# Projections cut into two halves, and a state update on 64 of 128 channels, in an eight-core attention layer

## The chip, the cores and the metric

One Trainium2 chip, eight cores (two dies of four). Each core runs the same program on its own 512 query tokens of one of two batch rows, with a window of up to 2048 keys. The time is the device time in microseconds (us) of the slowest core. Before the change it is 431.58 us, the median of three runs (430.72 to 434.52).

## The reference

The reference is one transformer layer: an attention with two halves, a projection, layer norms, and a gated feed-forward part. What the change touches is the attention:

```python
qk = x @ W_attn
q, k = jnp.split(qk, 2, axis=-1)          # 16 heads of 16 channels
scores = jnp.einsum('bhtd,bhsd->bhts', q, k) * scale
attn = jax.nn.softmax(jnp.where(causal, scores, NEG_INF), axis=-1)
y = jnp.einsum('bhts,bhsd->bhtd', attn, v)
e = v[:, :, 1:, :] - y[:, :, :-1, :]
k2 = _heads(x[:, :-1, :] @ W_k2, H)
qa = -jax.nn.leaky_relu(-q2 * scale, negative_slope=LEAKY_SLOPE)
ka = jax.nn.sigmoid(MA_K * (k2 * scale))
w = jnp.tril(jnp.einsum('bhtd,bhsd->bhts', qa, ka))
y2 = jnp.einsum('bhts,bhsd->bhtd', w, e)  # linear attention: a running state
```

Since the second attention has no softmax, its past is a state: for every head the sum over tokens of ka (16 channels) times e (16 channels).

## The kernel before

**Stretches, groups, units.** The 2048 tokens of the window are four blocks of 512, n = 0 to 3; the last one is the core's own and is handled as two halves of 256, so there are five stretches. In each stretch the 16 heads are done in four groups of four heads, so there are 20 groups, q = 0 to 19 (groups 0 to 3 are block 0, 4 to 7 block 1, 8 to 11 block 2, 12 to 19 the core's own block). A group goes through its keys in units of 128 keys (256 keys for the own block's halves): 4 units in a group of block 0, 8 in block 1, 12 in block 2, then 7 and 8. The last four units of a group in blocks 1 and 2, and all four in block 0, lie on the diagonal: their scores are narrower (512, 384, 256, 128 queries) and have to be masked.

**One unit.** TensorE writes the scores of two heads (L972, into `s_ps`, half 0), multiplies the probabilities of the unit before the last by the values (L989, into `o_ps`), and writes the scores of the other two heads (half 1). ScalarE takes the exponential of each half (L555, into `probs`). On the diagonal VectorE then masks the probabilities (L760), and TensorE waits for this mask before it multiplies by the values two units later. `LAG = 2` is this distance.

**Steps.** All other work is cut into steps, which a table written by hand puts into units. `schedule()` is that table: `add(q, [(u, name, args)])` puts a step into unit u counted from the start of group q. Every engine runs through the same table in the same order and does its own part of each step: TensorE does the matrix products of a unit's steps behind the unit's scores; ScalarE does its part behind the unit's two exponentials; VectorE does its part of a unit's steps **ahead of the masks of that unit**, and copies `o_ps` out of PSUM (L751) in unit 2 of the next group ahead of that unit's steps. The steps are:

- L (n, 0 to 2): the layer norm of block n on VectorE in three parts: statistics (L175, L179), the inverse root (12 small operations, L186 to L192), the scaling (L637). X (n, k): transposes of the result (L1034) and a copy by ScalarE (L573).
- S (n, s): the projections of block n to q and k, four of them with s = 0 to 3 (odd s is q here, as `K, Q = 0, 1` says). Each is two matrix products of 128x512 in f32 (L1044), one for each half of the 256 input channels. ScalarE copies the sum out as f16 (L580), VectorE writes the rest (L663) and takes the largest value (L645); for the q of block 3 it also does L658 and L660. SyncE stores the parts and loads them back as stacks.
- F (n, c): the same for k2 (L1052, two token tiles of 128x256, two products each), then an exponential by ScalarE (L593), one addition by GpSimd (L481). R (n, i): the reciprocal (L905, VectorE) and a product by GpSimd (L493), which give ka. B (n): a bound from the largest values (L1057, L684 to L691), from which every engine decides at the start of a block whether a slower path is needed; it isn't here.
- T (q): transposes of group q's output (L1062), its division by the row sums (L767 to L775), and e on GpSimd (L502), which needs the values of the next token, loaded from DRAM (`v_next`).
- G (q), M (q): the state update of group q, `ka` times e (L1071), four products in G, three or one in M, and VectorE's sum into `state` (`run`, L781, L783). K, V, A, Y, P, E, N, U, D, Z belong to the own block and the feed-forward part.

PSUM has two banks for the steps (`aux_ps`), taken in turns by `bank_of`.

## Time and profile before

| | |
|---|---|
| median of three runs | 431.58 us |
| the profiled execution | 435.24 us, of which its slowest core spans 433.3 us |
| spans of the eight cores | 425.0 to 433.3 us |
| TensorE busy on the slowest core | 386.0 us (89%) |
| ScalarE busy | 303.5 us (70%) |
| VectorE busy | 226.3 us (52%) |
| GpSimd busy | 60.8 us (14%) |

The profile is that of the slowest core, core 4. In it a matrix product in f32 shows as two records of the same line, one of f16 as one; "x8" on line 1071 is four products. A record's length holds the way through the array too, so what a matrix product takes from its engine is read from the start of one row to the start of the next. "idle before" is the time that an engine stood still ahead of an instruction, with what ended the wait.

### The profile page before, as it was taken

How to read it: one execution, taken by the hardware profiler on the slowest of the kernel's cores; microseconds unless marked ns; L12 is line 12 of the kernel's file. 1: busy time of each engine (PE TensorE's matmuls, PEld its weight loads, DVE VectorE, ACT ScalarE, POOL GpSimd, SP SyncE). 2: the span in 40 equal slices, each digit the busy share in tenths (PEclk: the TensorE clock that was granted, in tenths of full speed). 3: DMA queues.
4: the chain of work that ended last, by engine and by line, in shares of the span. 5: the costliest groups of instructions: out<-in, count | busy, mean ns of one | idle time of the engine just before them, and what ended most of it. 6: DMA issues, size and time to landing. Idle time of an engine off the chain costs nothing.

```text
span 433.3 us, 8980 instructions; the slowest of 8 cores (425.0 to 433.3 us)
## 1 busy us (share of the span) xinstructions
PE 386.0 (89%) x3490; PEld 168.7 (39%) x3490; DVE 226.3 (52%) x597; ACT 303.5 (70%) x372; POOL 60.8 (14%) x74
## 2 busy tenths in 40 slices
PE   7777999798989989899998989999999997997982
PEld 2333344222325323233332234554455543545452
DVE  3566376586562496443554223323326687754645
ACT  1136467769776898778989899889886895492041
POOL 6004022220102031000410011010000012100010
PEclk9788899989999999999999999999999998999998
DMA  6678324302180002303303262420100000000000
GB/s 152 112 223 205 113 68 130 88 2 73 44 226 14 13 26 75 104 7 85 86 2 110 80 154 74 129 45 6 40 8 2 8 2 8 2 26 2 0 2 28
DMA packets 35557, 27.85 MB, mean 64 GB/s; under 512 B 10913, under 2 KB 34722, under 8 KB 35490
## 3 DMA queue, kind: packets, MB, share of 16 engines
q1 hardware_dynamic: 35506, 27.19, 23.3%
q8 instruction: 30, 0.49, 0.5%
q14 instruction: 21, 0.17, 0.2%
HBM read 16.69 MB, written 10.49 MB: 63 GB/s over the span
## 4 chain that ended last, share of the span: by engine, by line
PE 65%; ACT 12%; DVE 12%; issue 9%; DMA 2%; DVEq 0%; ACTq 0%; SPq 0%
PE o_ps L989 22%; PE s_ps L972 14%; ACT probs L555 9%; PE aux_ps L1044 8%; PE aux_ps L1052 4%; PE aux_ps L1071 4%; PE s_ps L1184 2%; PE aux_ps L1062 2%; DMA x_block<-in_x 2%; PE aux_ps L1117 2%; PE aux_ps L1126 1%; DVE e_padded L868 1%; PE aux_ps L1094 1%; DVE probs L760 1%; PE aux_ps L1099 1%
## 5 line engine op out<-in xcount | busy, mean ns | idle before, releaser
L555 ACT ACTIVATE probs<-s_ps 128x1024 f32<-128x1024 f32 (+3 forms) x312 | 272.3, 929 | 45.1 <-PE s_ps L972 43.1
L989 PE MATMUL o_ps<-probs,v_and_one 128*32 128x256 f32 (+3 forms) x1728 | 152.0, 449 | 4.0 <-DVE probs L760 2.6
L972 PE MATMUL s_ps<-q_stack,k_stack 52*128 52x256 f16 (+3 forms) x864 | 112.2, 308 | 13.6 <-ACT probs L555 12.4
L972 PEld LDWEIGHTS s_ps<-q_stack,k_stack 52*128 52x128 f16 x864 | 33.1, 93 | 137.6 <-ACT probs L555 96.8
L760 DVE TENSOR_TENSOR probs<-probs,causal 128x256 f32<-128x256 f32 x128 | 54.5, 462 | 24.9 <-ACT probs L555 24.4
L989 PEld LDWEIGHTS o_ps<-probs,v_and_one 128*32 128x32 f32 x1728 | 41.1, 109 | 46.8 <-issue 32.3
L502 POOL TENSOR_TENSOR e_padded<-v_next,y_padded 128x256 f32<-128x256 f32 (+1 forms) x20 | 12.9, 643 | 197.8 <-DVE y_padded L775 181.9
L1044 PE MATMUL aux_ps<-xn_t,w_all 128*128 128x512 f32 x64 | 36.3, 699 | 0.5 <-ACT xn_t L573 0.5
L580 ACT ACTIVATE parts_sb<-aux_ps,part_scale 128x512 f16<-128x512 f32 x16 | 11.0, 688 | 21.2 <-PE aux_ps L1044 21.2
L663 DVE SCALAR_TENSOR_TENSOR parts_sb<-aux_ps,part_scale,parts_sb 128x512 f16<-128x512 f32 x16 | 12.0, 750 | 26.4 <-ACT parts_sb L580 26.2
L905 DVE RECIPROCAL ka_exp<-ka_exp 128x256 f32<-128x256 f32 x12 | 20.3, 1725 | 4.5 <-issue 4.5
L493 POOL TENSOR_SCALAR ka_tokens<-ka_exp,valid 128x256 f32<-128x256 f32 x16 | 14.9, 934 | 49.2 <-DVE ka_exp L905 29.9
L751 DVE COPY o_t<-o_ps 128x512 f32<-128x512 f32 (+1 forms) x20 | 11.6, 578 | 15.3 <-PE o_ps L989 11.3
L1071 PE MATMUL aux_ps<-e_padded,ka_tokens 128*128 128x64 f32 x128 | 18.4, 282 | 0.0
L1044 PEld LDWEIGHTS aux_ps<-xn_t,w_all 128*128 128x128 f32 x64 | 12.4, 214 | 14.1 <-issue 12.5
L1071 PEld LDWEIGHTS aux_ps<-e_padded,ka_tokens 128*128 128x128 f32 x128 | 15.9, 191 | 3.6 <-issue 3.2
L1052 PE MATMUL aux_ps<-w_all,xn_t 128*128 128x256 f32 x64 | 17.2, 418 | 0.0
L918 DVE SCALAR_TENSOR_TENSOR local_products<-aux_ps,qa_unscale,before 128x512 f32<-128x512 f32 x16 | 12.0, 748 | 9.9 <-PE aux_ps L1085 9.6
L481 POOL TENSOR_SCALAR ka_exp<-ka_exp 128x512 f32<-128x512 f32 x6 | 9.2, 1534 | 53.4 <-ACT ka_exp L593 53.4
L1062 PE MATMUL aux_ps<-ident_f,o_t 128*128 128x128 f32 x64 | 11.2, 287 | 5.4 <-DVE o_t L751 5.4
L597 ACT CAST x1n_t_hi<-aux_ps 128x512 f16<-128x512 f32 x2 | 1.2, 582 | 20.7 <-PE aux_ps L1109 20.7
L767 DVE TENSOR_SCALAR inv_sum<-aux_ps 128x16 f32<-128x16 f32 (+1 forms) x20 | 3.4, 168 | 20.7 <-PE aux_ps L1062 20.5
(130 smaller groups left out, 335.2 us busy)
## 6 DMA issues: line engine op xcount, KB each, us to landing
parts_dram<-parts_sb SPq DMA_DIRECT2D x20, 256.0 KB, 2.2
k_stack<-parts_dram SPq DMA_DIRECT2D x16, 192.0 KB, 3.5
q_stack<-parts_dram SPq DMA_DIRECT2D x16, 192.0 KB, 3.7
parts_dram<-parts_sb SPq DMA_DIRECT2D x20, 128.0 KB, 1.9
...
```

The source lines that it names most:

```text
L493: nc.gpsimd.tensor_scalar(kan[:, n % 2, i], kex[:, i], valid[:, tile:tile + 1], None, ALU.mult).then_inc(kan_ready, 1)
L502: nc.gpsimd.tensor_tensor(e[:, 0:k, :, 0:D], vnext[:, q % 2, 0:k].rearrange("p i (j d) -> p i j d", d=D), y[:, 0:k, :, 0:D], ALU.subtract) ...
L555: nc.scalar.activation(pr[:, unit % PRING, half, :, t0:t1], s_ps[:, 2 * half:2 * half + 2, t0:t1], ACT.Exp, scale=exp_scale).then_inc(prob ...
L663: last = nc.vector.scalar_tensor_tensor(hi_lo[:, s, 1], src, scale, hi_lo[:, s, 0], ALU.mult, ALU.subtract).then_inc(lo_ready, 1)
L760: nc.vector.tensor_tensor(tile, tile, causal[:].unsqueeze(1).to_broadcast([P, 2, P]), ALU.min).then_inc(masked, 1)
L905: nc.vector.reciprocal(kex[:, i], kex[:, i]).then_inc(inverse_ready, 1)
L972: last = nc.tensor.matmul(s_ps[:, 2 * half + odd, at + t0:at + LEN[q]], ks[of, pair, chunk * P:(chunk + 1) * P], qs[of, pair, OFF[q] + t0: ...
L989: last = nc.tensor.matmul(o_ps[PAD * j:PAD * (j + 1), q % 2, t0:LEN[q]], va[:, chunk, v0:v0 + PAD], pr[:, unit % PRING, j // 2, j % 2, at ...
L1044: last = nc.tensor.matmul(bank, w[:, k, c0:c0 + P], xt[:, k], start=(k == 0), stop=(k == KT - 1))
L1052: last = nc.tensor.matmul(bank[:, i * C:(i + 1) * C], xt[:, k, tok], w[:, k, 0:C], start=(k == 0), stop=(k == KT - 1))
L1062: last = nc.tensor.transpose(bank[:, i * P:(i + 1) * P], ot[:, i * P:(i + 1) * P], idf[:])
L1071: last = nc.tensor.matmul(bank[:, r * CG:(r + 1) * CG], kan[:, n % 2, c0 + c, m * P:(m + 1) * P], e[:, c, :, 0:D], start=(c == 0), stop=(c ...
```

## The change

Two things change.

**S and F in two halves.** For blocks 1 to 3 (the second to the fourth) the first matrix product of a projection (or the first token tile of F) becomes a step of its own, `s` or `f`, in an earlier unit; `S` and `F` do the second one, and what ScalarE and VectorE do stays with `S` and `F`. `s` and `f` have no copy of their own and write into the bank of their S or F. In the table the steps spread over more units, and others move with them: F of block n + 1 goes from the groups of block n into the first units of block n + 1's own groups (for block 3: it stays in group 10), and R, L, X and B move as the diff shows.

**The state update on 64 channels.** A group's four heads own 64 channels of k2. Before, G and M loaded the 128 channels of two groups as weights and summed all of them; now they load 64, put the result into 64 of the 128 partitions by `tile_position`, and VectorE adds 64 partitions. GpSimd clears `run` once at the start.

```diff
-    add(0, [(0, "X", (1, 0)), (1, "X", (1, 1)), (2, "S", (1, 0)), (3, "S", (1, 1)), (4, "S", (1, 2)), (5, "S", (1, 3)),
-            (6, "F", (1, 0)), (8, "F", (1, 1)), (9, "B", (1,))])
+    add(0, [(0, "X", (1, 0)), (1, "X", (1, 1))])
+    add(0, [(2 + 2 * i + k, "sS"[k], (1, i)) for i in range(4) for k in range(2)] + [(10, "B", (1,))])
     q = NG
-    add(q, [(u, "R", (1, u)) for u in range(TPB)])
-    add(q + 1, [(u, "L", (2, u)) for u in range(3)] + [(3 + k, "X", (2, k)) for k in range(KT)])
-    add(q + 2, [(s, "S", (2, s)) for s in range(4)])
-    add(q + 3, [(0, "F", (2, 0)), (1, "F", (2, 1)), (2, "B", (2,))])
+    add(q, [(0, "f", (1, 0)), (1, "F", (1, 0)), (2, "f", (1, 1)), (4, "F", (1, 1))] + [(4 + i, "R", (1, i)) for i in range(TPB)])
+    add(q + 1, [(i, "L", (2, i)) for i in range(3)] + [(4, "X", (2, 0)), (5, "X", (2, 1)), (7, "s", (2, 0))])
+    add(q + 2, [(0, "S", (2, 0)), (1, "s", (2, 1)), (2, "S", (2, 1)), (4, "s", (2, 2)), (5, "S", (2, 2)), (7, "s", (2, 3))])
+    add(q + 3, [(0, "S", (2, 3)), (4, "B", (2,))])
     q = 2 * NG
-    add(q, [(0, "R", (2, 0)), (1, "R", (2, 1)), (2, "R", (2, 2)), (7, "R", (2, 3))])
-    add(q, [(4, "L", (3, 0)), (5, "L", (3, 1)), (6, "L", (3, 2)), (8, "X", (3, 0)), (9, "X", (3, 1))])
-    add(q + 1, [(0, "S", (3, 0)), (1, "S", (3, 1)), (4, "S", (3, 2)), (5, "S", (3, 3))])
-    add(q + 2, [(0, "F", (3, 0)), (1, "F", (3, 1)), (2, "B", (3,))] + [(4 + u, "R", (3, u)) for u in range(TPB)])
+    add(q, [(0, "f", (2, 0)), (1, "F", (2, 0)), (2, "f", (2, 1)), (4, "F", (2, 1))] + [(4 + i, "R", (2, i)) for i in range(TPB)])
+    add(q, [(8, "L", (3, 0)), (9, "L", (3, 1)), (10, "L", (3, 2)), (11, "X", (3, 0))])
+    add(q + 1, [(0, "X", (3, 1)), (1, "s", (3, 0)), (2, "S", (3, 0)), (4, "s", (3, 1)), (5, "S", (3, 1)), (7, "s", (3, 2)), (8, "S", (3, 2)), (9, "s", (3, 3)), (10, "S", (3, 3))])
+    add(q + 2, [(0, "f", (3, 0)), (1, "F", (3, 0)), (2, "f", (3, 1)), (4, "F", (3, 1)), (5, "B", (3,))] + [(7 + u, "R", (3, u)) for u in range(TPB)])
...
-                                last = nc.tensor.matmul(bank[:, r * CG:(r + 1) * CG], kan[:, n % 2, c0 + c, m * P:(m + 1) * P], e[:, c, :, 0:D],
-                                                        start=(c == 0), stop=(c == chunks - 1))
+                                last = nc.tensor.matmul(bank[half_of(q), r * CG:(r + 1) * CG], kan[:, n % 2, c0 + c, q % NG * CG:(q % NG + 1) * CG], e[:, c, :, 0:D],
+                                                        start=(c == 0), stop=(c == chunks - 1), tile_position=(0, q % 2 * CG), skip_group_check=True)
```

Line numbers of the changed kernel are 7 to 19 higher than those of before (masks L767, splits L670 and L665, reciprocals L913). What moves is seen at three places. The first is VectorE at the end of group 9 and the start of group 10, before: both steps of q (L658 to L645) are done and the state's sum follows, and only then come eight masks, those of the four diagonal units of group 9.

```order
L658 TENSOR_SCALAR q_leak<-aux_ps 128x512
L660 SCALAR_TENSOR_TENSOR qa_t<-aux_ps,q_leak 128x512
L663 SCALAR_TENSOR_TENSOR parts_sb<-aux_ps,part_scale,parts_sb 128x512
L645 TENSOR_REDUCE peak<-parts_sb 128x1
L674 TENSOR_TENSOR peak_so_far<-peak_so_far,peak 128x4
L679 TENSOR_TENSOR peak_prod<-peak_so_far 128x2
L783 TENSOR_TENSOR state<-state,aux_ps 128x64
L760 TENSOR_TENSOR probs<-probs,causal 128x2x128 x8
L751 COPY o_t<-o_ps 128x512
```

Now, at the same place:

```order
L790 TENSOR_TENSOR state<-state,aux_ps 64x64
L670 SCALAR_TENSOR_TENSOR parts_sb<-aux_ps,part_scale,parts_sb 128x512
L652 TENSOR_REDUCE peak<-parts_sb 128x1
L767 TENSOR_TENSOR probs<-probs,causal 128x2x128 x4
L665 TENSOR_SCALAR q_leak<-aux_ps 128x512
L667 SCALAR_TENSOR_TENSOR qa_t<-aux_ps,q_leak 128x512
L670 SCALAR_TENSOR_TENSOR parts_sb<-aux_ps,part_scale,parts_sb 128x512
L652 TENSOR_REDUCE peak<-parts_sb 128x1
L681 TENSOR_TENSOR peak_so_far<-peak_so_far,peak 128x4
L686 TENSOR_TENSOR peak_prod<-peak_so_far 128x2
L767 TENSOR_TENSOR probs<-probs,causal 128x2x128 x4
L758 COPY o_t<-o_ps 128x512
```

The q step of unit 10 and its six operations stand ahead of the masks of units 10 and 11. The second place is VectorE from the start of block 1 (group 4), before: four reciprocals (steps R) around the copy of group 3's output.

```order
L948 UNCONDITIONAL_BRANCH
L905 RECIPROCAL ka_exp<-ka_exp 128x256 x2
L781 COPY state<-aux_ps 128x64
L751 COPY o_t<-o_ps 128x512
L905 RECIPROCAL ka_exp<-ka_exp 128x256 x2
L767 TENSOR_SCALAR inv_sum<-aux_ps 128x16
L769 RECIPROCAL inv_sum<-inv_sum 128x16
L775 TENSOR_TENSOR y_padded<-aux_ps,inv_sum 128x16x16
L760 TENSOR_TENSOR probs<-probs,causal 128x2x128 x2
```

Now, from the copy of group 3's output on:

```order
L758 COPY o_t<-o_ps 128x512
L774 TENSOR_SCALAR inv_sum<-aux_ps 128x16
L776 RECIPROCAL inv_sum<-inv_sum 128x16
L782 TENSOR_TENSOR y_padded<-aux_ps,inv_sum 128x16x16
L913 RECIPROCAL ka_exp<-ka_exp 128x256
L767 TENSOR_TENSOR probs<-probs,causal 128x2x128 x2
L913 RECIPROCAL ka_exp<-ka_exp 128x256
L788 COPY state<-aux_ps 64x64
L767 TENSOR_TENSOR probs<-probs,causal 128x2x128 x2
L913 RECIPROCAL ka_exp<-ka_exp 128x256
L767 TENSOR_TENSOR probs<-probs,causal 128x2x128 x2
L913 RECIPROCAL ka_exp<-ka_exp 128x256
```

The copy no longer stands behind reciprocals, and each of the four diagonal units of group 4 has one reciprocal ahead of its masks. The third place is TensorE in group 0, units 2 and 3, before:

```order
L989 MATMUL o_ps<-probs,v_and_one 32x512 x4
L972 MATMUL s_ps<-q_stack,k_stack 128x256 x2
L1044 MATMUL aux_ps<-xn_t,w_all 128x512 x2
L972 MATMUL s_ps<-q_stack,k_stack 128x128 x2
L989 MATMUL o_ps<-probs,v_and_one 32x384 x4
```

Now:

```order
L997 MATMUL o_ps<-probs,v_and_one 32x512 x4
L980 MATMUL s_ps<-q_stack,k_stack 128x256 x2
L1038 MATMUL aux_ps<-xn_t,w_all 128x512
L980 MATMUL s_ps<-q_stack,k_stack 128x128 x2
L997 MATMUL o_ps<-probs,v_and_one 32x384 x4
```

One product of the projection is left in this unit; its other one comes a unit later.

## Rows read from the trace of the kernel before

**Rows 1.** Windows, blocks 0 to 2: length, busy PE PEld DVE ACT POOL, clock, DMA, GB/s.
```profile
35.80:76.80 41.00, 37.44 (x249) 15.40 (x248) 24.54 (x58) 27.38 (x42) 8.82 (x9) 0.92 0.45 123
76.80:149.80 73.00, 66.53 (x487) 24.16 (x486) 40.70 (x98) 55.88 (x71) 11.71 (x12) 0.98 0.24 66
149.80:248.90 99.10, 92.07 (x679) 29.59 (x678) 50.23 (x106) 88.19 (x108) 14.30 (x15) 1.00 0.22 64
```

**Rows 2.** Timeline of TensorE, group 9, units 5 to 8: start us, us, instruction.
```profile
186.87 0.39 PE L972 MATMUL s_ps<-q_stack,k_stack 52*128 52x512 f16 x2
187.19 1.07 PE L989 MATMUL o_ps<-probs,v_and_one 128*32 128x512 f32 x8
188.19 0.39 PE L972 MATMUL s_ps<-q_stack,k_stack 52*128 52x512 f16 x2
188.50 1.98 PE L1044 MATMUL aux_ps<-xn_t,w_all 128*128 128x512 f32 x4
190.42 0.39 PE L972 MATMUL s_ps<-q_stack,k_stack 52*128 52x512 f16 x2
...
192.06 1.10 PE L1071 MATMUL aux_ps<-e_padded,ka_tokens 128*128 128x64 f32 x8
193.09 0.39 PE L972 MATMUL s_ps<-q_stack,k_stack 52*128 52x512 f16 x2
...
194.41 0.61 PE L972 MATMUL s_ps<-q_stack,k_stack 52*128 52x512 f16 x4
194.95 0.64 PE L989 MATMUL o_ps<-probs,v_and_one 128*32 128x512 f32 x4
```

**Rows 3.** Timeline of TensorE, S (3, 2): its first two, last three, last two records.
```profile
184.95 1.12 PE L1044 MATMUL aux_ps<-xn_t,w_all 128*128 128x512 f32 x2
...
185.48 1.45 PE L1044 MATMUL aux_ps<-xn_t,w_all 128*128 128x512 f32 x3
...
185.91 1.02 PE L1044 MATMUL aux_ps<-xn_t,w_all 128*128 128x512 f32 x2
```

**Rows 4.** Timeline of TensorE: step B (2), weights of one column.
```profile
140.35 0.24 PE L1057 MATMUL aux_ps<-head_of_channel,peak_prod 128*1 128x8 f32 x4
140.53 0.39 PE L972 MATMUL s_ps<-q_stack,k_stack 52*128 52x512 f16 x2
```

**Rows 5.** Timeline behind S (3, 1), then S (1, 2): copy, largest value; end, masks.
```profile
178.31 0.69 ACT L580 ACTIVATE parts_sb<-aux_ps,part_scale 128x512 f16<-128x512 f32 x1 [0.40 <-PE aux_ps L1044]
...
181.32 0.69 DVE L645 TENSOR_REDUCE peak<-parts_sb 128x1 f32<-128x512 f16 x1
...
53.42 0.34 PE L972 MATMUL s_ps<-q_stack,k_stack 52*128 52x384 f16 x2
...
55.82 0.75 DVE L760 TENSOR_TENSOR probs<-probs,causal 128x256 f32<-128x256 f32 x2
```

**Rows 6.** Timeline of VectorE: a norm's three parts and a reciprocal.
```profile
158.15 1.40 DVE L175 BATCH_NORM_STATS2 st<-x_block 128x6 f32<-128x256 f32 x4
...
162.39 1.38 DVE L637 TENSOR_SCALAR xn_block<-x_block,mv 128x256 f32<-128x256 f32 x4
163.87 1.75 DVE L905 RECIPROCAL ka_exp<-ka_exp 128x256 f32<-128x256 f32 x1
```

**Rows 7.** Timeline, start of block 1: VectorE, then TensorE.
```profile
82.76 3.37 DVE L905 RECIPROCAL ka_exp<-ka_exp 128x256 f32<-128x256 f32 x2 [3.73 <-issue]
...
86.94 0.63 PE L1062 MATMUL aux_ps<-ident_f,o_t 128*128 128x128 f32 x4 [2.81 <-DVE o_t L751]
```

**Rows 8.** Windows of 10 us around that wait, columns as in rows 1.
```profile
80.00:90.00 10.00, 7.19 (x50) 2.32 (x50) 7.24 (x7) 6.02 (x8) 2.78 (x3) 0.92 0.10 35
90.00:100.00 10.00, 9.08 (x78) 2.83 (x76) 7.55 (x30) 8.17 (x12) 1.62 (x2) 0.91 0.01 2
```

**Rows 9.** Timeline of GpSimd: e of group 4.
```profile
107.71 0.73 POOL L502 TENSOR_TENSOR e_padded<-v_next,y_padded 128x256 f32<-128x256 f32 x1 [15.93 <-DMA v_next<-xn_dram]
```

**Rows 10.** Timeline of ScalarE: four full exponentials without a pause.
```profile
77.24 3.77 ACT L555 ACTIVATE probs<-s_ps 128x1024 f32<-128x1024 f32 x4 [0.53 <-PE s_ps L972]
```

More of the change, by code:

```diff
@@ L334, in own_place_free @@
         def own_place_free(engine):
[L336 removed]
+            step_up(engine, "F", OWN, 1)
             engine.wait_ge(kan_ready, TPB * NQ)
@@ L1021, in project, with projection, tokens @@
                     return last
+                def projection(bank, n, s, ks):
+                    c0 = (1 + (s % 2 == K)) * C + s // 2 * P
+                    for k in ks:
+                        step_read(pe, "X", n, k)
+                        if (n, s, k) == (0, 0, 1):
+                            pe.wait_ge(wtop_chain, 4)
+                            nc.tensor.matmul(s_ps[:, 1, 0:2], pr[0:2, 0, 0, 0, 0:P], wdiag[:], start=True, stop=True).then_inc(wpow_up, 1)
+                        last = nc.tensor.matmul(bank, w[:, k, c0:c0 + P], xt[:, k], start=(k == 0), stop=(k == KT - 1), skip_group_check=True)
+                    return last
+                def tokens(bank, n, c, tiles):
+                    for k in range(KT):
+                        step_read(pe, "X", n, k)
+                    for i in tiles:
+                        tok = slice((2 * c + i) * P, (2 * c + i + 1) * P)
+                        for k in range(KT):
+                            last = nc.tensor.matmul(bank[:, i * C:(i + 1) * C], xt[:, k, tok], w[:, k, 0:C], start=(k == 0), stop=(k == KT - 1), skip_group_check=True)
+                    return last
                 def step(name, args):
-                    if name in BANKLESS:
+                    if name in BANKLESS and name not in ("s", "f"):
                         return
-                    b, use = bank_of(name, *args), use_of(name, *args)
+                    b, use = bank_of(name.upper(), *args), use_of(name.upper(), *args)
                     bank = aux[:, b]
                     at_least(pe, read[b], use - 1)
+                    if name == "s":
+                        projection(bank, *args, [0])
+                        return
+                    if name == "f":
+                        tokens(bank, *args, [0])
+                        return
                     if name == "X":
```

38 lines of the change are left out of this document (14 added, 24 removed).

## The prediction

> **What bounds the kernel now.** First the windows by block [rows 1]. In each of the three blocks TensorE is busy 91 to 93% of the time and ScalarE 67 to 89%; what TensorE has left is 3.6, 6.5 and 7.0 us. So TensorE sets the pace nearly everywhere, and no rearrangement in these blocks can bring more than what those idle microseconds hold, unless it also takes work off TensorE. Then the timeline of TensorE in group 9 [rows 2], to see what one unit costs. A unit with an S goes from 186.87 to 190.42, 3.55 us. The plain unit behind G starts at 193.09; its successor's values stand at 194.95, and scores stand 0.32 ahead of values (186.87, 187.19), so it ends at 194.63: 1.54 us. ScalarE needs 1.83 us for the same unit: four full exponentials without a pause take 3.77 us from the first start to the last end [rows 10]; with 1.03 for the last one they start (3.77 - 1.03) / 3 = 0.913 apart, and a unit has two. A unit with an S is thus TensorE's by 1.7 us, a plain unit ScalarE's by 0.3. These 0.3 are what a half can fill.
>
> **Cutting S and F in two.** The four records of S (3, 2) start at 184.95, 185.48, 185.91 and so on, and the scores behind them at 186.87 [rows 2, 3]. The first record takes 0.53, the middle ones 0.43, the last 0.53: coming in and going out cost 0.1 us each. Scores that are followed by a step take 0.31 (188.19 to 188.50), scores followed by scores 0.23 (194.41 to 194.63), another 0.08. So a whole S adds 1.92 + 0.08 = 2.00 us to a unit, and a half adds 0.53 + 0.53 + 0.08 = 1.14; two halves are 2.28. F has the same total of columns (eight records, the same 1.92) and the same price. There are 18 cuts (12 S, 6 F), so TensorE gets 18 x 0.28 = 5.0 us more work. The page TensorEngine Tiling (Array Packing) of the Trainium skill, section Tiling Modes, says why one should expect that: changing the tiling mode drains the engine. Scores run on 52 of 64 rows, projections on all 128, so each half is one more change there and back, and the rows agree.
>
> In return a half in a plain unit costs 1.54 + 1.14 = 2.68 against ScalarE's 1.83: an S unit plus a plain unit were 3.55 + 1.54 to 1.83 = 5.1 to 5.4 and are now 5.36. By itself the cut of a full unit is worth nothing to 0.3 us.
>
> **Half the weights in G and M.** G is 8 records in 1.03 us (192.06 to 193.09) [rows 2]. With 0.13 for coming in and going out, as at S, 0.112 is left for each. Step B, with one weight column, has 4 records in 0.18 us to the next scores [rows 4], with 0.10 for going out 0.02 each, so next to nothing of the 0.112 is independent of the weight columns. No row shows 64 columns in one tile. Its price lies between 0.02 and 0.112; I take 0.06, half of G's and a little more, as it is nearest to a rule that goes by columns. That is 8 x 0.052 = 0.42 us less per G, 0.31 per M of three products, 0.10 per M of one, and for all records (12 G of four products, four M of three, four of one, 64 products or 128 records) 6.7 us of TensorE's time, with bounds of 0 and 11.8. By the page TensorE: Matmul & The Clock Gate of the Trainium skill, section LDWEIGHTS, a load takes its columns over 1.2 in ns, an estimate of 53 for 64 columns; the saving would be 128 x (0.107 - 0.053) = 6.9 by it.
>
> **What moves, stage by stage.** I went through the groups unit by unit with the prices above, TensorE's order and VectorE's order. Steps stand ahead of the masks of their unit on VectorE, and values wait for masks two units later. The delay from the end of an S to the end of its unit's masks is 53.42 to 56.57, 3.15 us [rows 5]. Before, an S unit followed an S unit, 2.8 to 3.1 us, and the wait was hidden. A unit with a half is 2.2 us on the diagonal.
>
> Block 0 (all units diagonal): two F leave, -4.0. Four cuts, +1.1. Two G, -0.9. The values behind S (1, 0) and S (1, 1) wait 3.15 less 2.5, so 0.6 each; behind S (1, 2), where T of group 0 puts 1 us more ahead of the masks, 1.2. B (1) now stands one unit behind S (1, 3) instead of four; its input is ready 2.9 us behind S, TensorE is there after 1.5 to 2.0 (0.9), and the values behind it wait 0.5. Waits +3.8, sum 0.
>
> Block 1: F of block 1 enters (+4.0 and two cuts 0.6), F of block 2 leaves (-4.0), S of block 2 cut (+1.1), four G (-1.7). The wait of 2.81 at T (3) goes [rows 7]: VectorE still stands 3.73 us at the start of the block, but there is no reciprocal ahead of the copy any more and TensorE comes 3 us later. What is late next: the four reciprocals (records of 1.75, 1.7 from start to start [rows 6]) now stand in the four diagonal units. VectorE has 4 x (1.7 + 0.75) there and then the norm's first two parts, 4.24 us (158.15 to 162.39) [rows 6], ahead of the copy for T (4); TensorE waits 0.6 and 1.3 for masks and 1.1 at T (4). The norm ends later, and G (4) waits for v_next, which came at 107.71, 5 us behind that norm [rows 9]: +0.8. The masks behind S (2, 2), unit 5, +0.8. New waits 4.6, the old wait -2.8 and 0.8 at G (5). The rest of the halves fall into idle TensorE time (-2.2) and the half-rate stretch of rows 8 is no longer full of TensorE work (-1.5). Sum -2.7 (4.0 + 0.6 - 4.0 + 1.1 - 1.7 + 4.6 - 3.6 - 2.2 - 1.5).
>
> Block 2: F of block 2 enters, +4.0. Eight cuts, +2.2. Four G, -1.7. The norm of block 3 moves from units 4 to 6 to units 8 to 10, all diagonal: 5.6 us of norm and 3 of masks stand in a queue that TensorE passes in 5; the values and X (3, 0) in unit 11 wait 1.8. S (3, 3) moves from unit 5 to unit 10. It is a q step of block 3: copy, four operations and the bound's two, from 178.20 to 182.01 for S (3, 1) [rows 5], then 0.4 and the masks 0.75, 4.9 us. The values of unit 10 are due 1.1 + 0.3 behind S (3, 3): **TensorE waits 3.4 us** at the start of group 10. S (3, 2) in unit 8, 0.4. The reciprocals of block 3 move from units 4 to 7 of group 10 to units 7 to 10: 1.5 at the start of group 11. Waits 7.1. Of the 7.0 us that TensorE had idle, 4.8 get filled. Sum +6.8.
>
> Own block: G (11), four M of three, four of one: -0.4 - 1.2 - 0.1, sum -1.7. M stands where TensorE is late for ScalarE in the next two units, so it counts. Clearing `run` at the start lies under the load of x. SyncE is not moved past anything new: stack (3, 3) waits for scores of groups 8 and 9 as before.
>
> Total 0 - 2.7 + 6.8 - 1.7 = +2.4 us.
>
> **The clock.** Behind TensorE's wait of 2.81 us the granted clock is 0.92 and 0.91 over two slices of 10 us [rows 8], that is, stretches at 1.2 instead of 2.4 GHz that lost (0.08 + 0.09) x 10 = 1.7 us of full-rate work. The new wait of 3.4 us lies ahead of units with F halves, which are TensorE's. I expect one such fall: +1.7, between none and two (0 to 3.4). The page TensorE: Matmul & The Clock Gate of the Trainium skill, in its section HAM oscillation, describes the same, each pause of the matmul stream followed by a stretch at the low rate.
>
> With it +4.1 us. The profiled execution took 435.24 (span 433.3, 1.9 around it), so 439.3 there; it lies 3.7 above the median of 431.58, so I say 435.5 for the median.
>
> **Rivals.** (a) The masks are not late: VectorE's queue runs further ahead than I have it, or ScalarE's stock of exponentials covers the waits. Half of the 15.5 us of new waits gone is -7.7, no fall of the clock: 435.5 - 7.7 - 1.7 = 426.1 at the far end, 430 with a quarter. Faster by over 1% if the masks come within 2 us of an S; against it speaks the 3.15 of rows 5, for it ScalarE's 1.83 against 1.54 in plain units. (b) G is no cheaper: another 5.5 us, 441; for it, that a tile of 64 columns is in no row. (c) G goes to the price of B: 128 x 0.04 less, of which about 4 us count, 431.5. (d) No fall of the clock: 433.8. ScalarE as the new bound is no rival: its idle 17.1 and 10.9 us in blocks 1 and 2 [rows 1] could only be used up if TensorE had as much room, and it has 6.5 and 7.0.
>
> **How the numbers follow.** A measurement of this kernel can tell about 1% from no change, 4.3 us. My forecast with a fall of the clock, 435.5, range 433 to 438, has 0.42, and about half of it lies above 435.9. (d) 0.2, all within 1%. (a) 0.2, 426 to 431, of which half is below 427.3. (b) 0.1, slower. (c) 0.08, within. So faster 0.13, same 0.49, slower 0.38. The range 428 to 440 leaves out the far ends of (a) and (b).
>
> **What would show it.** After: TensorE's first wait in group 10 on a mask, 3 us; the records of G 0.06 apart; each S half 1.06 us; no wait of 2.8 at T (3) but three of about 1 around the start of group 5; from group 4 to group 8 about 70 us instead of 73, from 8 to 12 106 to 108 instead of 99. It is wrong if values in unit 0 of group 10 start within 1 us of their scores.

## The result and the profile after

The changed kernel takes 437.38 us (436.61 to 477.91, four runs), the one before 431.34 us beside it (430.72 to 434.52). The ratio is 1.0124, 95% interval 1.0069 to 1.0179: slower by 1.2%, which is 5.4 us. The longest run of after is disturbed, and the ratio leaves it out, as every ratio below does with such runs.

The windows of the three blocks in the changed kernel, on its slowest core, answer to [rows 1] (same columns).

```profile
31.20:70.97 39.77, 32.39 (x232) 11.32 (x233) 23.54 (x56) 26.50 (x40) 4.76 (x6) 0.96 0.51 144
70.97:142.22 71.25, 64.65 (x487) 21.53 (x486) 38.46 (x98) 56.59 (x71) 12.00 (x12) 1.00 0.25 68
142.22:251.50 109.28, 98.80 (x694) 31.15 (x695) 48.72 (x106) 90.56 (x110) 19.19 (x17) 0.97 0.20 58
```

Blocks 0 and 1 are 1.2 and 1.75 us shorter, block 2 is 10.2 us longer, and TensorE now has 10.5 us without work in it (109.28 - 98.80) where it had 7.0. The loss is in block 2. The timeline of TensorE shows where, at the start of group 10.

```profile
195.83 0.85 PE L997 MATMUL o_ps<-probs,v_and_one 128*32 128x384 f32 x8
196.61 0.66 PE L980 MATMUL s_ps<-q_stack,k_stack 52*128 52x128 f16 x4
200.68 1.08 PE L997 MATMUL o_ps<-probs,v_and_one 128*32 128x256 f32 x8 [3.41 <-DVE probs L767]
201.70 0.61 PE L980 MATMUL s_ps<-q_stack,k_stack 52*128 52x512 f16 x2
202.24 2.08 PE L1047 MATMUL aux_ps<-w_all,xn_t 128*128 128x256 f32 x4
204.25 0.61 PE L980 MATMUL s_ps<-q_stack,k_stack 52*128 52x512 f16 x2
```

The values of unit 10 of group 9 wait 3.41 us for their masks, and behind the wait a half of F takes 2.01 us (202.24 to 204.25) where it takes 1.06 at full rate. The timeline of VectorE gives the reason for the wait: six operations of the q step of unit 10 stand ahead of the last four masks, and the first of them waits for ScalarE's copy of the projection's sum. VectorE has time to spare here, it stands idle for 2.64 us; but its queue is in order, and masks whose inputs are ready wait behind an operation whose input is not.

```profile
192.50 1.42 DVE L767 TENSOR_TENSOR probs<-probs,causal 128x256 f32<-128x256 f32 x4
196.57 0.69 DVE L665 TENSOR_SCALAR q_leak<-aux_ps 128x512 f32<-128x512 f32 x1 [2.64 <-ACT parts_sb L587]
...
198.79 0.69 DVE L652 TENSOR_REDUCE peak<-parts_sb 128x1 f32<-128x512 f16 x1
...
199.78 1.42 DVE L767 TENSOR_TENSOR probs<-probs,causal 128x256 f32<-128x256 f32 x4
```

Windows of 10 us show the granted clock behind that wait, and again in the feed-forward part (columns as in [rows 1]).

```profile
190.00:200.00 10.00, 6.80 (x43) 1.79 (x42) 5.96 (x13) 5.93 (x10) 0.00 (x0) 0.99 0.21 47
200.00:210.00 10.00, 9.32 (x46) 3.90 (x46) 1.90 (x5) 5.52 (x6) 1.49 (x1) 0.67 0.44 126
360.00:370.00 10.00, 7.57 (x76) 3.71 (x73) 8.08 (x17) 5.29 (x8) 2.54 (x5) 0.85 0.03 8
```

A mean of 0.67 of full speed means that part of the window ran at 1.2 instead of 2.4 GHz; (0.01 + 0.33) x 10 = 3.4 us of full-rate work are lost there. The wait is 3.41 us on every core, but not what follows: on cores 3 and 5 the two windows are at 1.00 and 0.83, a loss of 1.7 us. The third row is in group 18, where the code differs only in one M of one product: before, three of the eight cores had 0.83 in this window and five 1.00; after, all eight have 0.83 to 0.85.

What one half and one G now take, in the timeline of TensorE in group 9, against [rows 2]:

```profile
179.76 0.39 PE L980 MATMUL s_ps<-q_stack,k_stack 52*128 52x512 f16 x2
...
181.40 1.12 PE L1038 MATMUL aux_ps<-xn_t,w_all 128*128 128x512 f32 x2
182.46 0.39 PE L980 MATMUL s_ps<-q_stack,k_stack 52*128 52x512 f16 x2
...
184.09 0.68 PE L1090 MATMUL aux_ps<-e_padded,ka_tokens 128*64 128x64 f32 x8
184.71 0.39 PE L980 MATMUL s_ps<-q_stack,k_stack 52*128 52x512 f16 x2
```

A half is 1.06 us, its unit 2.70 (179.76 to 182.46). A G is 0.62 us where it was 1.03. And the other waits: the timeline of TensorE in block 1, at T (3), around the start of group 5, at G (4), and in unit 5 of group 6, is the answer to [rows 7].

```profile
80.42 0.66 PE L1081 MATMUL aux_ps<-ident_f,o_t 128*128 128x128 f32 x4
...
89.54 0.64 PE L997 MATMUL o_ps<-probs,v_and_one 128*32 128x256 f32 x8 [0.83 <-DVE probs L767]
...
91.81 0.43 PE L997 MATMUL o_ps<-probs,v_and_one 128*32 128x128 f32 x8 [1.09 <-DVE probs L767]
...
96.66 0.63 PE L1081 MATMUL aux_ps<-ident_f,o_t 128*128 128x128 f32 x4 [0.35 <-DVE o_t L758]
...
104.98 0.65 PE L1090 MATMUL aux_ps<-e_padded,ka_tokens 128*64 128x64 f32 x8 [1.92 <-issue]
...
125.55 0.85 PE L997 MATMUL o_ps<-probs,v_and_one 128*32 128x384 f32 x8 [1.03 <-DVE probs L767]
```

T (3) no longer waits. G (4) does, 1.92 us, put down to nothing in the row; GpSimd's record of e (4) ends just ahead of it, at 104.16 + 0.72 = 104.88.

### The profile page after: what moved, and what is told of

Read it like the earlier page. It is cut to its first block, busy times and chain, and to the rows that moved or that the text cites. A ratio compares the mean times of both kernels' runs of the same rounds, so it can differ in the third digit from the quotient of the medians.

```text
span 434.8 us, 9000 instructions; the slowest of 8 cores (433.0 to 434.8 us)
## 1 busy us (share of the span) xinstructions
PE 381.8 (88%) x3490; PEld 160.7 (37%) x3490; DVE 222.6 (51%) x597; ACT 305.6 (70%) x372; POOL 63.0 (14%) x75
## 3 DMA queue, kind: packets, MB, share of 16 engines
q1 hardware_dynamic: 35506, 27.19, 23.5%
## 4 chain that ended last, share of the span: by engine, by line
PE 63%; DVE 17%; ACT 11%; issue 8%; DVEq 0%; ACTq 0%
PE o_ps L997 21%; PE s_ps L980 14%; ACT probs L562 8%; PE aux_ps L1038 6%; PE aux_ps L1047 4%; DVE probs L767 3%; PE s_ps L1152 2%; DVE ka_exp L913 2%; PE s_ps L1203 2%; PE aux_ps L1081 2%; PE aux_ps L1090 2%; ACT parts_sb L587 2%; PE aux_ps L1136 2%; DVE parts_sb L670 1%; PE aux_ps L1145 1%
## 5 line engine op out<-in xcount | busy, mean ns | idle before, releaser
L980 PE MATMUL s_ps<-q_stack,k_stack 52*128 52x256 f16 (+3 forms) x864 | 114.1, 308 | 11.2 <-ACT probs L562 9.5
L980 PEld LDWEIGHTS s_ps<-q_stack,k_stack 52*128 52x128 f16 x864 | 33.4, 93 | 142.2 <-ACT probs L562 89.7
L767 DVE TENSOR_TENSOR probs<-probs,causal 128x256 f32<-128x256 f32 x128 | 50.7, 438 | 15.1 <-ACT probs L562 14.7
L1038 PE MATMUL aux_ps<-xn_t,w_all 128*128 128x512 f32 x64 | 35.2, 645 | 0.3 <-ACT xn_t L580 0.2
L670 DVE SCALAR_TENSOR_TENSOR parts_sb<-aux_ps,part_scale,parts_sb 128x512 f16<-128x512 f32 x16 | 12.0, 750 | 32.6 <-ACT parts_sb L587 32.3
L913 DVE RECIPROCAL ka_exp<-ka_exp 128x256 f32<-128x256 f32 x12 | 20.7, 1738 | 0.8 <-POOL ka_exp L486 0.8
L1047 PE MATMUL aux_ps<-w_all,xn_t 128*128 128x256 f32 x64 | 20.3, 455 | 0.1
L498 POOL TENSOR_SCALAR ka_tokens<-ka_exp,valid 128x256 f32<-128x256 f32 x16 | 16.3, 1020 | 27.1 <-ACT ka_exp L600 16.4
L774 DVE TENSOR_SCALAR inv_sum<-aux_ps 128x16 f32<-128x16 f32 (+1 forms) x20 | 3.4, 170 | 30.5 <-PE aux_ps L1081 30.3
L1047 PEld LDWEIGHTS aux_ps<-w_all,xn_t 128*128 128x128 f32 x64 | 13.0, 221 | 5.0 <-issue 2.9
L1090 PE MATMUL aux_ps<-e_padded,ka_tokens 128*64 128x64 f32 x128 | 11.7, 229 | 1.9 <-issue 1.9
L580 ACT COPY xn_t<-aux_ps 128x512 f32<-128x512 f32 x8 | 4.7, 595 | 12.3 <-PE aux_ps L1067 12.3
L1038 PEld LDWEIGHTS aux_ps<-xn_t,w_all 128*128 128x128 f32 x64 | 10.1, 192 | 8.3 <-issue 5.5
```

The costliest lines, as they stand in the source:

```text
L498: nc.gpsimd.tensor_scalar(kan[:, n % 2, i], kex[:, i], valid[:, tile:tile + 1], None, ALU.mult).then_inc(kan_ready, 1)
L670: last = nc.vector.scalar_tensor_tensor(hi_lo[:, s, 1], src, scale, hi_lo[:, s, 0], ALU.mult, ALU.subtract).then_inc(lo_ready, 1)
L767: nc.vector.tensor_tensor(tile, tile, causal[:].unsqueeze(1).to_broadcast([P, 2, P]), ALU.min).then_inc(masked, 1)
L913: nc.vector.reciprocal(kex[:, i], kex[:, i]).then_inc(inverse_ready, 1)
L980: last = nc.tensor.matmul(s_ps[:, 2 * half + odd, at + t0:at + LEN[q]], ks[of, pair, chunk * P:(chunk + 1) * P], qs[of, pair, OFF[q] + t0: ...
L1038: last = nc.tensor.matmul(bank, w[:, k, c0:c0 + P], xt[:, k], start=(k == 0), stop=(k == KT - 1), skip_group_check=True)
```

## The experiments

Eleven kernels ran. The table gives, for the kernels before and after and for each of them, how long the groups took in us: from the first scores of a group to the first scores of the next, on each core, then the median of the eight cores. The sum is that of the columns from 0-3 to 11.

| kernel | 0-3 | 4-5 | 6-7 | 8-9 | 10 | 11 | sum | 12-17 | 18 | ratio to before |
|---|---|---|---|---|---|---|---|---|---|---|
| before | 40.5 | 34.8 | 38.5 | 51.2 | 24.4 | 23.5 | 212.9 | 98.1 | 25.7 | 1 |
| after | 39.3 | 36.4 | 34.5 | 54.6 | 30.4 | 24.2 | 219.4 | 96.4 | 26.9 | 1.0124 (1.0069 to 1.0179) |
| after_g128 | 40.7 | 36.7 | 34.9 | 55.6 | 29.8 | 24.6 | 222.3 | 98.1 | 25.7 | 1.0295 (1.0264 to 1.0326) |
| s_early | 39.8 | 35.7 | 34.5 | 56.3 | 24.4 | 24.2 | 214.9 | 96.4 | 26.3 | 1.0062 (1.0032 to 1.0091) |
| masks_first | 35.3 | 37.9 | 33.4 | 58.5 | 25.6 | 28.2 | 218.9 | 96.4 | 26.5 | 1.0138 (1.0120 to 1.0156) |
| uncut | 46.1 | 34.9 | 35.3 | 56.0 | 30.3 | 24.2 | 226.8 | 96.4 | 26.9 | 1.0299 (1.0266 to 1.0333) |
| moved | 35.5 | 37.3 | 33.4 | 54.5 | 23.9 | 23.1 | 207.7 | 96.4 | 26.5 | 0.9901 (0.9869 to 0.9932) |
| moved_uncut | 36.3 | 36.6 | 34.2 | 53.5 | 24.1 | 23.1 | 207.8 | 96.4 | 26.5 | 0.9855 (0.9803 to 0.9908) |
| moved2 | 35.5 | 35.9 | 33.4 | 54.5 | 23.9 | 23.1 | 206.3 | 96.4 | 27.1 | 0.9834 (0.9798 to 0.9870) |
| g64_only | 39.5 | 34.6 | 37.7 | 50.4 | 23.9 | 23.1 | 209.2 | 96.4 | 27.0 | 0.9901 (0.9866 to 0.9935) |
| r_late | 37.8 | 34.6 | 37.7 | 50.4 | 23.9 | 23.1 | 207.5 | 96.4 | 25.7 | 0.9875 (0.9848 to 0.9902) |
| r_late_mf | 38.9 | 32.5 | 37.7 | 50.4 | 23.9 | 23.1 | 206.5 | 96.4 | 27.7 | 0.9829 (0.9801 to 0.9857) |
| r_split | 38.2 | 32.5 | 37.7 | 50.4 | 23.9 | 23.1 | 205.8 | 96.4 | 27.1 | 0.9828 (0.9790 to 0.9866) |

The first column has to be read with care. Block 0 has the same code in g64_only and r_late, and takes 39.5 and 37.8 us; the granted clock in it differs from core to core (core 5 has 0.91 in g64_only and 1.00 in r_late, 40.1 and 37.2 us). So differences of 1 to 2 us in this column say nothing of an edit by themselves, and the 1.7 us between the sums of g64_only and r_late are of this kind.

### g64_only: the update on 64 channels alone

The kernel before with the changed lines of G and M, `half_of` and `run`, and no edit of the table.

> The kernel before with only the state update of G and M (and its sums) on 64 channels; table and whole S and F as before. Theory 1 (a G record costs about 0.06 us instead of 0.112, and G stands where TensorE sets the pace): 12 G x 0.42 + 4 M x 0.31 + 4 M x 0.10, most of it on the path, so 5 to 6 us less than before, 425 to 426.5. Rival (the table is what counts, G has cover from ScalarE): within 1.5 us of before, 430 to 432.

Measured 426.49 us (before beside it 431.59), as theory 1 expected. This half of the change is a gain of 1%.

### after_g128: the changed table with full weights

```diff
-  matmul(bank[half_of(q), ...], kan[..., q % NG * CG:(q % NG + 1) * CG], e[...], tile_position=(0, q % 2 * CG), ...)
+  matmul(bank[:, ...], kan[..., m * P:(m + 1) * P], e[...], ...)
```

> The changed kernel with G and M on all 128 channels of two groups again (weights of 128 columns); the table and the cuts stay. Theory 1: 5 to 6 us more than the changed kernel, 442.5 to 443.5. Rival (in the new table G lies under waits for masks): under 2 us more, 438 to 439.5.

Measured 443.33 us, as theory 1 expected: 6.0 more than after. The two halves of the change about add up: the table costs 3.0% with full weights (1.0295) and 2.3% with half of them (1.0124 / 0.9901), the update gives 1.0% in the old table and 1.7% in the new one.

### s_early: the halves of block 3 in units 0 to 7

```diff
-    add(q + 1, [(0, "X", (3, 1)), (1, "s", (3, 0)), (2, "S", (3, 0)), (4, "s", (3, 1)), ... (10, "S", (3, 3))])
+    add(q + 1, [(0, "X", (3, 1))] + [(s + k + s, "sS"[k], (3, s)) for s in range(4) for k in range(2)])
```

> The changed kernel with the eight halves of block 3's projections in units 0 to 7 of group 9 instead of 1 to 10, so that none stands in a diagonal unit. Theory 1: the wait of 3.4 us at the start of group 10 goes, and with it the low clock behind it (some 3 us in group 10); a wait of about 1 us for the masks of unit 8 comes instead. 437.4 - 3.4 - 3 + 1: 431.5 to 433. Rival 1 (the clock falls there whatever waits, for the long low-use stretch ahead): 434 to 435. Rival 2 (ScalarE would have held TensorE there anyway): 436 to 437.

Measured 433.28 us, 0.3 above the range of theory 1. Group 10 goes from 30.4 to 24.4 us, what it took before; groups 8 and 9 give 1.7 back. The windows of this kernel on core 1, to be held against those of after:

```profile
190.00:200.00 10.00, 8.52 (x68) 2.07 (x64) 5.91 (x14) 7.81 (x12) 0.00 (x0) 1.00 0.00 0
200.00:210.00 10.00, 10.00 (x71) 3.93 (x67) 1.54 (x4) 8.77 (x10) 2.05 (x2) 1.00 0.64 173
```

The clock is full in both. So the projections in the diagonal units of group 9 make the wait and the fall in group 10, and moving them undoes 0.6% of the 1.2%. That it is the q step of unit 10 among them is read from the timeline of VectorE above.

### masks_first: masks ahead of steps on VectorE

```diff
+                        if PACK[q] * u >= DIAG[q]:
+                            mask(q, u)
                         for name, args in steps_after(FIRST[q] + u):
                             step(name, args)
-                        if PACK[q] * u >= DIAG[q]:
-                            mask(q, u)
```

> The changed kernel with one thing turned round on VectorE: in a unit the masks come ahead of the steps. Theory 1 (steps ahead of masks make the values late, 15 us of waits and the fall of the clock behind the longest): most of the 14.8 us that TensorE idles for L767 goes, and the clock stays up in group 10; what comes back are later copies for T, X and B, some 3 to 4 us. 437.4 - 14 - 3 + 4: 424 to 427. Rival (the cuts themselves cost it, 18 more changes of mode and five microseconds): the waits go but reappear at the steps, 433 to 437.

Measured 437.41 us, not a microsecond less than after: **the expectation failed**. The rival's waits that reappear at the steps came, though not its cause, as moved_uncut below shows. Block 0 is 4.0 us shorter and group 10 4.8, as hoped, but groups 8 and 9 are 3.9 us longer and group 11 4.0. The timeline of TensorE on core 1, at unit 11 of group 8, shows a wait that is larger than any mask's was there:

```profile
160.68 0.23 PE L980 MATMUL s_ps<-q_stack,k_stack 52*128 52x128 f16 x2
164.12 1.09 PE L1067 MATMUL aux_ps<-ident_f,xn_block 128*128 128x128 f32 x4 [3.21 <-DVE xn_block L644]
```

and that of VectorE what comes before it:

```profile
156.95 0.42 DVE L767 TENSOR_TENSOR probs<-probs,causal 128x256 f32<-128x256 f32 x1 [0.49 <-ACT probs L562]
157.29 1.40 DVE L176 BATCH_NORM_STATS2 st<-x_block 128x6 f32<-128x256 f32 x4
...
162.59 1.38 DVE L644 TENSOR_SCALAR xn_block<-x_block,mv 128x256 f32<-128x256 f32 x4
163.89 0.75 DVE L767 TENSOR_TENSOR probs<-probs,causal 128x256 f32<-128x256 f32 x2
```

The norm of block 3 cannot begin before the masks of unit 8, and TensorE, no longer held up by masks, is at X (3, 0) 3.2 us before it is ready. From 157.29 to 163.97 VectorE works without a pause, 6.7 us, and TensorE is through with its scores of unit 11 at 160.91. So here VectorE does have more to do than TensorE leaves time for, and which of two things in a unit comes first decides what TensorE waits for, not whether it waits. In group 11 it is the reciprocals of block 3: GpSimd makes ka from the last of them, and TensorE waits for it at step K (0).

```profile
226.80 0.63 PE L1096 MATMUL aux_ps<-ident_f,ka_tokens 128*128 128x128 f32 x4 [2.02 <-POOL ka_tokens L498]
```

With this my theory changed from "the masks are late" to "norm and reciprocals are in the diagonal units".

### uncut: the changed table, projections whole

```diff
-                    if name in BANKLESS and name not in ("s", "f"):
+                    if name in BANKLESS:
...
-                        last = projection(bank, *args, range(KT) if args[0] == 0 else [1])
+                        last = projection(bank, *args, range(KT))
```

and the same for `tokens`.

> The kernel after with its table unchanged, but the half steps do nothing and each S and F does both of its products at its own place; 64 channels as after. Tells the price of the cuts from that of the moves. Theory 1 (the moves cost, the cuts are nearly free): TensorE's busy time falls by about 5 us (18 cuts at 0.28 us), but the units that held the second half grow from 2.7 to 3.55 us while those of the first half fall to ScalarE's 1.8, so the time is within 2 us of the after's 437.4. Rival (the cuts themselves make the loss): 432 or less.

Measured 443.57 us, 6 more than after and outside both expectations. From group 4 on the two kernels are alike (180.7 against 180.1 in the sum of groups 4 to 11), so there the cuts are worth nothing, as theory 1 said. All of the loss is in block 0, 46.1 us against 39.3: a whole S in a short diagonal unit leaves its masks later still. The timeline of TensorE on core 1:

```profile
53.31 1.51 PE L997 MATMUL o_ps<-probs,v_and_one 128*32 128x384 f32 x8 [2.10 <-DVE probs L767]
...
62.33 0.43 PE L997 MATMUL o_ps<-probs,v_and_one 128*32 128x128 f32 x8 [2.36 <-DVE probs L767]
...
62.95 3.33 PE L1038 MATMUL aux_ps<-xn_t,w_all 128*128 128x512 f32 x4
```

The waits are 2.10 and 2.36 us where after has 0.95 and 1.50, and the S at 62.95 takes 3.27 us to G (its record starts at 66.22) instead of 1.9, since the clock is low. The low clock is most of the loss. Here is block 0 in uncut, on core 1 and on core 2, the only core whose clock stayed full (columns as in [rows 1]).

```profile
31.80:78.18 46.38, 35.98 (x232) 12.87 (x233) 24.03 (x57) 26.18 (x40) 5.13 (x6) 0.85 0.45 123
31.52:71.75 40.23, 30.05 (x233) 11.39 (x234) 22.88 (x55) 25.34 (x39) 4.14 (x5) 1.00 0.53 142
```

In after, core 0 has the full clock in block 0 and takes 38.8 us. By these two cores, one of each kernel, the whole S costs 1.4 us itself; the rest of the 6.8 us is the clock, which fell further on the other seven cores (0.85 to 0.88, against 0.92 to 1.00 in after).

### moved: norm and reciprocals out of the diagonal units

s_early and masks_first together, and:

```diff
-    ... + [(4 + i, "R", (2, i)) for i in range(TPB)])
-    add(q, [(8, "L", (3, 0)), (9, "L", (3, 1)), (10, "L", (3, 2)), (11, "X", (3, 0))])
+    ... + [(2, "R", (2, 0)), (3, "R", (2, 1)), (7, "R", (2, 2)), (UNITS[q] + 1, "R", (2, 3))])
+    add(q, [(4, "L", (3, 0)), (5, "L", (3, 1)), (6, "L", (3, 2)), (8, "X", (3, 0)), (9, "X", (3, 1))])
...
-    ... + [(7 + u, "R", (3, u)) for u in range(TPB)])
+    ... + [(u + (u > 0) + 3, "R", (3, u)) for u in range(TPB)])
```

R (1, 3) goes from unit 7 of group 4 to unit 4 of group 5.

> The kernel s_early with the masks ahead of steps on VectorE, the norm of block 3 back in units 4 to 6 of group 8 with its transposes in units 8 and 9, and the reciprocals of blocks 2 and 3 in full units, except one. All halves stay. Theory 1 (VectorE's work in diagonal units makes the waits and the low clock; halves as such cost nothing net): the waits of units 10 to 11 of groups 8 and 10 and those around the start of group 5 are gone, block 0 gains 4 us, and the time falls from 433.3 to 425 to 428. Rival (the halves' extra 5 us of TensorE's time stay on the path): 430 to 432.

Measured 426.27 us (before 430.67): in the range of theory 1. All halves are still there and the kernel is as fast as g64_only. Groups 10 and 11 take 23.9 and 23.1 us, to 0.1 what they take there. Not all of theory 1 came: around the start of group 5 a wait of 1.09 us for masks is left on core 1 and one of 2.08 us at G (4) (below), and groups 4 and 5 take 37.3 us where after takes 36.4. The gain of 11.7 us over after in groups 0 to 11 (219.4 to 207.7) has three parts. In block 0 it is 3.8 us, as in masks_first; no norm and no reciprocal moved there, so that is the order of masks and steps alone. In block 2 it is 7.7 us (109.2 to 101.5), of which s_early gives 4.3 (to 104.9); the other 3.4 come from norm, reciprocals and order together, which no run takes apart. Block 1 gives 0.2.

### moved_uncut: what is a cut worth when no mask is late?

The edit of uncut on moved.

> The kernel moved (426.27 us) with its table unchanged, but the half steps do nothing and each S and F does both of its products at its own place. With the masks ahead of the steps a whole S in front of a mask costs nothing on VectorE, so this shows what the cut is worth by itself. Theory 1 (a cut of 0.28 us of TensorE's time against as much filled idle time): within 2 us of moved, 425 to 428, with groups 6 to 11 within 1 us of it in sum. Rival (the cut is what keeps TensorE fed, as the loss of block 0 in the uncut kernel may be read): 430 or more, half of it in block 0.

The median is 426.56 us and the ratio 0.9855 (0.9803 to 0.9908), which is about 425 us: as theory 1 expected. Groups 0 to 11 take 207.8 us against 207.7 in moved, groups 6 to 11 134.9 in both. Where no step stands ahead of a mask, eighteen cuts change nothing that these runs can tell.

### moved2: one reciprocal a unit earlier

```diff
-    ... [(4, "R", (1, 3)), (4, "X", (2, 0)), ...
+    ... [(3, "R", (1, 3)), (4, "X", (2, 0)), ...
```

> The kernel moved with the last reciprocal of block 1 in unit 3 of group 5, ahead of T (4), instead of unit 4. In moved, GpSimd's product for it stands behind e of group 4, which waits for v_next, and G (4) waited 2.1 us. Theory: that wait shrinks by 1.1 us, the product's length: 425 to 425.5 against 426.3. Rival (the reciprocal ahead of the division of group 4's output only moves the wait): 426.3.

In moved, the timeline of TensorE on core 1 has at G (4):

```profile
101.52 0.65 PE L1090 MATMUL aux_ps<-e_padded,ka_tokens 128*64 128x64 f32 x8 [2.08 <-POOL ka_tokens L498]
```

and in moved2:

```profile
96.55 0.65 PE L1090 MATMUL aux_ps<-e_padded,ka_tokens 128*64 128x64 f32 x8 [0.30 <-issue]
```

The wait is 1.8 us shorter on this core and groups 4 and 5 are 1.4 shorter. The median is 424.67 us, a little below the expected range. The ratio, 0.9834 against 0.9901 in another set of runs, agrees with that, but the intervals touch.

### r_late, r_late_mf and r_split: the best of both

g64_only still waits at T (3). The timeline of TensorE on core 1 there:

```profile
81.61 1.09 PE L1069 MATMUL aux_ps<-ident_f,o_t 128*128 128x128 f32 x4 [3.22 <-DVE o_t L757]
```

r_late moves the four reciprocals behind T (3), on g64_only:

```diff
-    add(q, [(u, "R", (1, u)) for u in range(TPB)])
...
+            if q == NG - 1:
+                add(q + 1, [(3 + u, "R", (1, u)) for u in range(TPB)])
```

> The kernel before with the update on 64 channels, and only the four reciprocals of block 1 moved behind the transposes of group 3's output: units 3 to 6 of group 4 instead of 0 to 3. Theory: TensorE's wait of 3.2 us at the start of block 1 and the low clock behind it are gone, waits of under 1 us for masks come in units 6 and 7; 422 to 424 against 426.5 without the move. Rival: VectorE's 3.7 us pause at the start of the block comes later instead and the wait stays, 426 to 427.

```profile
77.70 0.63 PE L1070 MATMUL aux_ps<-ident_f,o_t 128*128 128x128 f32 x4 [0.46 <-DVE o_t L758]
```

The wait at T (3) is gone (0.46 in the row above), but the expected 422 to 424 were missed: 425.27 us, not told apart from g64_only. Groups 4 and 5 take 34.6 us in both. The next waits of TensorE on core 1 are now:

```profile
83.31 1.06 PE L997 MATMUL o_ps<-probs,v_and_one 128*32 128x512 f32 x8 [1.06 <-DVE probs L767]
...
85.95 0.85 PE L997 MATMUL o_ps<-probs,v_and_one 128*32 128x384 f32 x8 [1.31 <-DVE probs L767]
...
88.22 1.02 PE L997 MATMUL o_ps<-probs,v_and_one 128*32 128x256 f32 x8 [1.04 <-DVE probs L767]
```

That is 1.06 + 1.31 + 1.04 = 3.4 us of waits for masks, where one of 3.22 was taken away. Nor did the low clock go: on core 1 the windows from 80 to 90 and from 90 to 100 us are at 0.92 and 0.74 in r_late and at 0.66 and 1.00 in g64_only, 3.4 us of full-rate work either way.

r_late_mf puts the masks ahead of the steps as well:

> The same with the masks of a unit ahead of its steps on VectorE. If VectorE is 2 to 3 us behind at the start of group 5, as 4 reciprocals of 1.7 us and four units' masks in 10 us of TensorE's time say, T (4) waits up to 1 us here and the masks do not: 422 to 424, within 1 us of the one above. Rival (masks first delays the copies of x, T and G at other places, as it did in the table of after): 1 to 3 us more than the one above.

Measured 423.80 us, ratio 0.9829 (0.9801 to 0.9857), 1.7% below before: in the range of 422 to 424, 1.5 us under r_late, and the lowest median of all, though its interval does not set it apart from moved2, r_late or r_split. Groups 4 and 5 give 2.1 us. The theory behind the number held in part. The values still wait for masks, 0.45 and 1.42 us on all eight cores, and 1.09 us on six; behind them it is not T (4) that waits but X (2, 0), for up to 1.64 us. What also changed is the clock: from 80 to 100 us four of the eight cores are at 1.00 throughout (one in r_late). How much of the 2.1 us is owed to that is not separated. r_split moves one reciprocal on, to unit 3 of group 5:

> The best kernel so far, r_late_mf (423.8 us: the kernel before, 64 channels, masks ahead of steps, reciprocals of block 1 in units 3 to 6 of group 4), with the last of these reciprocals in unit 3 of group 5. Its 1.7 us leave VectorE's queue ahead of the copy of group 4's output. Theory: the waits of TensorE from unit 7 of group 4 to unit 1 of group 5, 2.3 us, fall below 1 us and the low clock of unit 2 of group 5 goes: 421 to 422.5. Rival (G (4) then waits for the product as in moved): 423 to 424.

Measured 424.92 us, ratio 0.9828 (0.9790 to 0.9866): no gain, a miss. The largest wait, that of the values in unit 0 of group 5, is the same in both. r_late_mf, core 1:

```profile
85.78 0.91 PE L997 MATMUL o_ps<-probs,v_and_one 128*32 128x256 f32 x8 [1.42 <-DVE probs L767]
```

and r_split, core 1:

```profile
87.15 0.64 PE L997 MATMUL o_ps<-probs,v_and_one 128*32 128x256 f32 x8 [1.42 <-DVE probs L767]
```

That wait is for the masks of unit 6, which stand behind the reciprocal of unit 5; the one that was moved stood behind them. The wait of 1.09 us in unit 1 of group 5 is gone in r_split, and groups 4 and 5 take 32.5 us all the same.

## Why the prediction came out as it did

The forecast was 435.5 us with a range of 428 to 440; 437.38 came. The sign, the place and the mechanism held. Two terms were too small, the clock behind the wait of group 10 and the wait at G (4), and a gain in block 0 that was not forecast made up for a part of that.

**Price of a half: right.** Forecast 1.06 and 1.14 with its change of scores; a half is 1.06 us and its unit 2.70 against 2.68. "Worth nothing to 0.3 us" holds by moved_uncut, 207.8 against 207.7 us over groups 0 to 11. The sentence left something out that uncut shows: in block 0 the cut also sets how late the masks are, and there, with masks behind steps, it is worth 6.8 us, 1.4 by itself and the rest by the clock.

**G and M on 64 channels: right.** Forecast 0.06 a record, 0.42 us a G, 6.7 us in all. A G went from 1.03 to 0.62 us. In the groups of the page by line, L1071 of before and L1090 of after:

```profile
L1071 PE MATMUL aux_ps<-e_padded,ka_tokens 128*128 128x64 f32 x128 | 18.4, 282 | 0.0
```
```profile
L1090 PE MATMUL aux_ps<-e_padded,ka_tokens 128*64 128x64 f32 x128 | 11.7, 229 | 1.9 <-issue 1.9
```

TensorE's records are 18.4 - 11.7 = 6.7 us shorter. Rival (b) is dead. The time gained is 5.1 us in g64_only and 6.0 between after_g128 and after. Groups 12 to 17 are 1.7 us shorter. They hold G (11), the four M of three products and one M of one, 0.42 + 1.25 + 0.10 = 1.8 at the forecast's prices. The forecast for the own block, also 1.7, counted the four M of one product as 0.1, where at its own 0.10 each they make 0.4; the other three lie in groups 18 and 19. The estimate of 6.9 us from the Trainium skill's page TensorE: Matmul & The Clock Gate, section LDWEIGHTS, agrees with the 6.7.

**The waits of block 2: right to 0.35 us.** Forecast 1.8, 0.4, 3.4 and 1.5 us at unit 11 of group 8, unit 10 of group 9, and the starts of groups 10 and 11; the units there hold 1.45, 0.43, 3.41 and 0.51 + 1.04 us of idle TensorE. Rival (a), that VectorE is far enough ahead, did not come. Nor did (c) and (d): a record of G costs 0.061 us and not 0.02, and the clock fell.

**The waits of blocks 0 and 1: one mis-sized.** In block 0, in order of time, 0.6, 0.6, 1.2, 0.9 and 0.5 were forecast; 0.69, 0.95, 1.50, 0.91 and 0.39 came. Around the start of group 5, 0.6, 1.3 and 1.1 were forecast, 0.83, 1.09 and 0.35 came. Behind S (2, 2) it was 0.8 and 1.03. G (4) was given 0.8 us of new wait and had 1.92. I had taken 5 us from the end of the norm to e (4). In the timelines of VectorE, SyncE and GpSimd of after it is 104.16 - (96.43 + 1.37) = 6.4 us; SyncE's transfer of v_next, issued at 101.65, lies between.

```profile
96.43 1.37 DVE L644 TENSOR_SCALAR xn_block<-x_block,mv 128x256 f32<-128x256 f32 x4
```
```profile
101.65 0.91 SPq L407 DMA_DIRECT2D v_next<-xn_dram  x2
```
```profile
104.16 0.72 POOL L507 TENSOR_TENSOR e_padded<-v_next,y_padded 128x256 f32<-128x256 f32 x1 [11.78 <-issue]
```

Block 1 was forecast at -2.7; groups 4 to 7 went from 73.3 to 70.9, -2.4, as other terms were a little better.

**The clock: the step that failed.** "One fall, 1.7 us, as behind the wait of 2.81 us" was the wrong size. There is one fall where it was forecast, but it costs 3.4 us on the slowest core. The window from 200 to 210 us is at 0.67 to 0.74 on six cores and 0.83 on two, behind a wait of 3.41 us on all eight. So the 1.7 us came on two cores and twice that on six: the wait fixes the place of the fall and not its price. I took the price of one fall and allowed two as an upper end, and the upper end came. And a second, unforeseen one: group 18 took 1.2 us more, because all eight cores are at 0.83 to 0.85 there instead of three. No experiment isolates the cause of that second fall: in the eleven kernels group 18 takes 25.7 to 27.7 us with the same steps, and what decides between them stays open. That a pause of TensorE is followed by a stretch at the low rate is what the windows show at group 10. The Trainium skill's page TensorE: Matmul & The Clock Gate, section HAM oscillation, describes such a sequence, and these windows agree with it.

**The sum.** Block 0 came out 1.2 us shorter where 0 was forecast, although its waits were longer than forecast (4.4 against 3.8 in sum). That was luck. On the slowest core of each profile its granted clock was 0.92 before [rows 1] and 0.96 after, 0.08 x 41.0 - 0.04 x 39.8 = 1.7 us of full-rate work that the forecast had no term for; without it the block would be 0.5 us longer. As g64_only and r_late show, that clock varies under the same code. Per stage, forecast and measured (medians over cores): block 0 0 and -1.2; block 1 -2.7 and -2.4; block 2 with its clock +8.5 and +10.1 (99.1 to 109.2); own attention -1.7 and -1.7; group 18 0 and +1.2. The forecast of +4.1 stands against +5.2 in the median core's span (428.3 to 433.5) and +5.4 by the ratio. The signs given for groups 8 to 11, 106 to 108 us, were missed by 1.2, which is the clock again. The chances do not follow from their own list either: half of 0.42 and the 0.1 of (b) make 0.31 for slower, not 0.38, and the list leaves 0.59 for no change, not 0.49.

The 439.3 us forecast for the profiled execution was not reached, 436.61. The profile of before was of a run 3.7 us above its median with one core 4.2 us behind the next (433.3 against 429.1), which entered block 0 at 35.8 us where the others did at 30.8 to 32.4; that difference does not carry over, and I should have worked from the median of its cores.
